# A mixture-of-experts stage whose work items may hold 320 tokens in place of 256, with the loop limits read into registers earlier

## The chip, the cores and the metric

The kernel runs on one core of a Trainium2 chip. The metric is the device time of one execution in microseconds (us), given as the median of three runs. In the profile PE is the matmul part of TensorE, PEld its weight loads, DVE is VectorE, ACT is ScalarE, POOL is GpSimd and SP is SyncE, which here only issues DMAs.

## What is computed

One transformer block on 1024 tokens (16 x 64) of width 1024: a windowed cross attention, an attention over heads, and a feed-forward part with routed experts. All the difference between the two kernels lies in the last part:

```python
scores = sigmoid(x @ gate_w)                      # 32 experts
# keep 2 of 4 groups, then the top 6 experts of each token
group_sizes = bincount(selected_experts, length=32)
g = ragged_dot(xs, w_gate, group_sizes)           # 1024 -> 704
u = ragged_dot(xs, w_up, group_sizes)
d = ragged_dot(silu(g) * u, w_down, group_sizes)  # 704 -> 1024
out = sum(d * weights) + shared expert (width 1408, seen by all tokens)
```

6144 (token, expert) pairs are spread over 32 experts, 114 to 307 to each, as the reference's routing gives them for its inputs. Two experts have more than 256 tokens: 282 and 307. None of the others has more than 236.

## The kernel before, in words

`program` runs the two attention parts, then `route`, then `experts`. Everything up to `experts` is one serial prefix; `experts` begins about 1747 us after the first instruction and lasts to the end.

**Routing.** `route` counts the tokens of each expert in tiles of 128 rows and cuts them into work items. An item is an expert and up to two tiles, so at most 256 tokens (`BLK`). An expert with an odd number of tiles gets an item of one tile first, and items of two after it. Each item has a class, the number of columns that its matmuls stream: 256, 240, ... 128 in steps of 16 (`CLASSES`, nine of them). Items are sorted by class, largest first. The table `bounds` holds where each class begins, `items` the expert and the tile numbers of each item. Each class loop runs at least once, so the first routed item runs as class 256, whatever it holds. All of this is one chain of small DVE instructions (L1384 to L1497), most of which wait for the one before (`link`). With these counts 282 becomes items of 128 and 154 tokens, 307 becomes 128 and 179.

**Items.** There are 42 items, numbered from 0 here: 8 of the shared expert (`SH_ITEMS`, two halves of its width, four blocks of 256 tokens each), and 34 routed ones. Every engine walks through all items in the same order (`each_item`, L1633): one loop over the shared items, then `NC + 1` reads of `bounds` into registers (`value_load`, L1637), then one loop for each class, whose body has that class's number of columns `n` as a constant.

**One item.** Its weights are 17 pieces of 128 x 1024 floats (`PIECES`: 11 of gate and up, `GU`, and 6 of down, `DC`), 512 KB each. SP loads a piece (L1648), ACT rounds it (L1790, `w_hi`), DVE subtracts to get the rest (L1732, `w_lo`). Tokens are split in the same way into hi and lo. A product of two split numbers is hi·hi + hi·lo + lo·hi. PE goes through the item like this (`body`, L1877 on):

- gate and up (`gate_up`): for each of 11 pieces 8 matmuls of the hi weights against hi and lo tokens at once, 2n columns, into two halves of a PSUM bank (L1853), and 8 of the lo weights against the hi tokens, n columns (L1855). ACT and DVE add the halves (L1808, L1753, L1814, L1757), apply Silu (L1811), multiply (L1762) and split the result (L1818, L1767).
- down (`down`): for each of 6 chunks, each tile of 128 tokens and each half of the 1024 outputs, three matmuls of 512 columns (L1868 to L1870), two for the last chunk (L1872, L1873), into banks 4 to 7. For two tiles this is 68 matmuls. Between the first chunks PE turns the next item's tokens (`turn_tokens`, L1840), 8 transposes to a tile.
- ACT and DVE scale the sums into `y` (L1829, L1780), and POOL adds them to the output by an indirect DMA.

**POOL's queue.** For item i, `columns(i)` reads each tile's number into a register (`item_field`, a `value_load`), and copies its row indices and weights from `tab` into `sidx` and `wcol` (L1696, L1697), two copies after one register read. PE may begin the down part of item i only after `columns(i)` (it waits for `s.cols`). Then POOL waits until PE has turned the tokens of item i+1, gathers those of i+2 (L1677, L1681), and scatters each tile's result (L1688), waiting for each scatter to land. In items 0 to 5 it also issues 8 small scatters of the routing table each (L1717), and ahead of `columns(6)` it loads the table that they made (L1722).

## Time and profile before

| what | value |
| --- | --- |
| three runs, median (lowest to highest) | 3622.82 us (3620.98 to 3629.08) |
| the profiled execution, its own time | 3616.26 us |
| its span, first to last instruction | 3614.6 us |
| mean granted TensorE clock, as a share of full speed | 0.952 |

The profile describes one execution. Its span lacks 1.7 us of that execution's own time, and it is 6.6 us faster than the median. A window such as 3266.02:3306.29 is a stretch in us from the start of the span. The windows used below each run from the first matmul of one item to the first of the next, so that the windows' lengths are what the items cost. Busy times of an engine in a window say how much of it the engine worked.

### The profile page before, as it was taken

What the parts mean: (1) busy time and instruction counts of PE and PEld (TensorE: products, weight loads), DVE (VectorE), ACT (ScalarE), POOL (GpSimd) and SP (SyncE); (2) the same over time, 40 slices, a digit from 0 to 9 for tenths busy, and PEclk for the clock granted to TensorE, in tenths of its full rate; (3) what the DMA queues carried; (4) which work ended last, traced back from release to release, by engine and by line L of the source; (5) the groups of instructions that cost most, each with busy time, mean ns of one, the idle gap of its engine ahead of it and who ended that gap; (6) DMA issues with size and microseconds to landing.
All of it is one profiled execution on the core that took longest, in us unless ns stands there. A gap on an engine that the chain in (4) does not pass through costs nothing.

```text
span 3614.6 us, 60834 instructions
## 1 busy us (share of the span) xinstructions
PE 3328.5 (92%) x19772; PEld 2918.7 (81%) x19772; DVE 2231.4 (62%) x3588; ACT 1652.0 (46%) x3032; POOL 752.6 (21%) x888
## 2 busy tenths in 40 slices
PE   7999997799696999988599999999999999999987
PEld 6788676688666999945488878888889999999976
DVE  4466523466434666512767767777777777777786
ACT  3233322233121343311466655556665666666675
POOL 0144100144101322111133311111111111122211
PEclk9999998899598999889799999999999999999998
DMA  2433332343034554243377767777778888888887
GB/s 98 156 124 112 101 117 102 100 126 102 27 114 139 159 160 142 84 165 122 134 232 233 226 204 230 236 240 242 243 241 251 260 257 261 268 271 263 291 290 255
DMA packets 233999, 666.57 MB, mean 184 GB/s; under 512 B 26960, under 2 KB 78576, under 8 KB 233872
## 3 DMA queue, kind: packets, MB, share of 16 engines
q1 hardware_dynamic: 197504, 549.92, 45.2%
q0 software_dynamic: 34256, 110.81, 12.6%
q10 hardware_dynamic: 2112, 4.19, 0.3%
q8 instruction: 74, 1.21, 0.1%
q14 instruction: 53, 0.43, 0.0%
HBM read 593.47 MB, written 71.45 MB: 184 GB/s over the span
## 4 chain that ended last, share of the span: by engine, by line
PE 44%; DMA 3%; issue 2%; DVE 1%; ACT 1%; POOL 0%; SPq 0%; DVEq 0%; POOLq 0%; ACTq 0%
PE bank L1853 17%; PE bank L1855 10%; PE bank L1868 5%; PE bank L1870 5%; PE bank L1869 5%; DMA raw<-in_e_w 2%; PE bank L1840 2%; PE bank L1873 1%; PE bank L1872 1%; DVE e_gu_lo L1732 0%; DMA out<-e_y,e_sidx 0%; ACT e_gu_hi L1790 0%; DVE e_dn_lo L1732 0%; POOL tmp_slots L1717 0%; ACT e_dn_hi L1790 0%
## 5 line engine op out<-in xcount | busy, mean ns | idle before, releaser
L1853 PE MATMUL bank<-e_xT,e_gu_hi 128*128 128x512 f32 (+8 forms) x3696 | 769.0, 350 | 15.9 <-DVE e_xT L1739 7.6
L1853 PEld LDWEIGHTS bank<-e_xT,e_gu_hi 128*128 128x128 f32 x3696 | 614.1, 189 | 64.5 <-issue 13.1
L1732 DVE TENSOR_TENSOR e_gu_lo<-raw,e_gu_hi 128x1024 fp32r<-128x1024 f32 x468 | 563.8, 1225 | 118.0 <-ACT e_gu_hi L1790 113.4
L1790 ACT ACTIVATE e_gu_hi<-raw 128x1024 fp32r<-128x1024 f32 x468 | 485.3, 1054 | 120.7 <-DMA raw<-in_e_w 83.4
L1855 PEld LDWEIGHTS bank<-e_xT,e_gu_lo 128*128 128x128 f32 x3696 | 481.6, 191 | 14.6
L1855 PE MATMUL bank<-e_xT,e_gu_lo 128*128 128x256 f32 (+8 forms) x3696 | 486.8, 275 | 0.0
L1732 DVE TENSOR_TENSOR e_dn_lo<-raw,e_dn_hi 128x1024 fp32r<-128x1024 f32 x252 | 308.8, 1226 | 88.6 <-ACT e_dn_hi L1790 82.7
L1868 PE MATMUL bank<-e_dn_hi,e_hT 128*128 128x512 f32 x780 | 317.1, 407 | 5.4 <-POOL e_wcol L1697 5.4
L1870 PE MATMUL bank<-e_dn_hi,e_hT 128*128 128x512 f32 x780 | 309.3, 396 | 0.0
L1869 PE MATMUL bank<-e_dn_lo,e_hT 128*128 128x512 f32 x780 | 308.9, 396 | 0.0
L1790 ACT ACTIVATE e_dn_hi<-raw 128x1024 fp32r<-128x1024 f32 x252 | 265.3, 1053 | 26.0 <-DMA raw<-in_e_w 25.8
L600 PE MATMUL bank<-a_wkvc,a_cT 128*128 128x256 f32 x1024 | 240.4, 385 | 1.9 <-DVEq L97 1.9
L1688 POOL DMA_INDIRECT out<-e_y,e_sidx x78 | 138.9, 1781 | 450.3 <-DVE e_y L1780 227.8
L600 PEld LDWEIGHTS bank<-a_wkvc,a_cT 128*128 128x128 f32 x1024 | 190.8, 192 | 25.2 <-issue 2.3
L932 POOL CAST h_w_hi<-h_raw 128x1024 fp32r<-128x1024 f32 x96 | 106.4, 1109 | 432.1 <-PE bank L1134 254.4
L1808 ACT ACTIVATE e_gl<-bank 128x256 f32<-128x256 f32 (+8 forms) x252 | 84.9, 337 | 217.9 <-PE bank L1855 217.8
L1677 POOL COPY e_gidx<-e_tab 128x1 int32 x88 | 50.0, 574 | 611.3 <-PE bank L1840 577.1
L1868 PEld LDWEIGHTS bank<-e_dn_hi,e_hT 128*128 128x128 f32 x780 | 148.1, 190 | 34.8 <-issue 4.0
L1870 PEld LDWEIGHTS bank<-e_dn_hi,e_hT 128*128 128x128 f32 x780 | 147.7, 189 | 34.6
L1869 PEld LDWEIGHTS bank<-e_dn_lo,e_hT 128*128 128x128 f32 x780 | 148.2, 190 | 29.2
L431 POOL TENSOR_TENSOR c_gap<-c_jbig,c_late 128x288 f32<-128x288 f32 x32 | 21.2, 662 | 658.9 <-DVE c_late L461 439.1
L1753 DVE TENSOR_TENSOR e_gs<-bank,e_gl 128x256 f32<-128x256 f32 (+8 forms) x252 | 91.7, 364 | 95.7 <-ACT e_gl L1808 92.3
(304 smaller groups left out, 6140.0 us busy)
## 6 DMA issues: line engine op xcount, KB each, us to landing
raw<-in_e_w SPq DMA_DIRECT2D x720, 512.0 KB, 4.5
h_raw<-in_heads_w SPq DMA_DIRECT2D x96, 512.0 KB, 4.0
a_cT<-in_ctxT SPq DMA_DIRECT2D x32, 1024.0 KB, 6.6
q_hw<-in_head_w SPq DMA_DIRECT2D x32, 512.0 KB, 3.5
m_raw<-in_wo SPq DMA_DIRECT2D x64, 256.0 KB, 2.7
tmp_kvr<-c_row SPq DMA_DIRECT2D x32, 384.0 KB, 7.3
q_x<-in_x SPq DMA_DIRECT2D x8, 512.0 KB, 3.5
m_wv<-in_head_v SPq DMA_DIRECT2D x32, 128.0 KB, 2.0
```

Of the source, the lines that this page charges most:

```text
L600: mm = pe.matmul(ps[LAT[i]][:, t * KVC:(t + 1) * KVC], cT[i][:, k, t * P:(t + 1) * P], wkvc[:, k, :], start=(k == 0), stop=(k == KC - 1))
L932: g.tensor_copy(w[j % HRING][0][:], raw[j % HRING][:]).then_inc(s.w_hi, 1)
L1688: q.indirect_dma_start(d.out[:, :], bass.IndirectOffsetOnAxis(ap=sidx[:, m:m + 1], axis=0), y[:, m, :], None, compute_op=ALU.add).then_inc ...
L1732: v.tensor_tensor(w_at(j)[1][:], raw_at(j)[:], w_at(j)[0][:], ALU.subtract).then_inc(s.w_lo, 1)
L1753: v.tensor_tensor(gs[0:r, 0:n], g_bank[0:r, 0:n], gl[0:r, 0:n], ALU.add).then_inc(s.g_sum, 1)
L1790: act.activation(w_at(j)[0][:], raw_at(j)[:], ACT.Copy).then_inc(s.w_hi, 1)
L1808: act.activation(gl[:, 0:n], ps[2 * (c % 2)][:, BLK:BLK + n], ACT.Copy).then_inc(s.g_half, 1)
L1853: pe.matmul(out[:, :, 0:n], w[0][:, k, :], xT[:, k, :, 0:n], start=(k == 0), stop=False)
L1855: mm = pe.matmul(out[:, 0, 0:n], w[1][:, k, :], xT[:, k, 0, 0:n], start=False, stop=(k == KC - 1))
L1868: pe.matmul(acc[:], hT[:, c, 0, cols], w[0][:, of_n], start=(c == 0), stop=False)
L1869: pe.matmul(acc[:], hT[:, c, 0, cols], w[1][:, of_n], start=False, stop=False)
L1870: pe.matmul(acc[:], hT[:, c, 1, cols], w[0][:, of_n], start=False, stop=False)
```

## The change

Items of a new class `WIDE` hold up to 320 tokens: two tiles of 128 and a third of 64 rows. The counts 282 and 307 become one item each, so there are 40 items. An expert's first item now takes up to 320 tokens if that finishes it, and 256 if not; there are no more one-tile items ahead of two-tile ones. In a wide item gate and up use three passes of 8 matmuls with 320 columns into one bank, so no halves have to be added. The down part runs on tiles 0 and 1 as before, and then once more over all 6 chunks for the third tile, into the banks of tile 0, after `y` of tile 0 has been taken. Each engine reads the class limits first thing (POOL after its first gather). The last shared item is a body of its own, because the third tile of the item after it has to be turned there.

```diff
-CLASSES = tuple(range(BLK, P - 1, -16))
+WIDE = 5 * P // 2
+REST = WIDE - BLK
+CLASSES = (WIDE,) + tuple(range(BLK, P - 1, -16))
@@ route @@
-                for j in range(2, T // P, 2):
-                    link(v.scalar_tensor_tensor(nblk[:], ntile[:], float(j), nblk[:], ALU.is_gt, ALU.add))
+                for j in range(1, T // BLK):
+                    link(v.scalar_tensor_tensor(nblk[:], cnt, float(j * BLK + REST), nblk[:], ALU.is_gt, ALU.add))
-                v.scalar_tensor_tensor(alone, nth, 0.0, i_odd, ALU.is_equal, ALU.mult)
-                link(v.scalar_tensor_tensor(off, nth, 2.0, i_odd, ALU.mult, ALU.subtract))
-                link(v.tensor_scalar(off, off, 0.0, None, ALU.max))
-                v.tensor_scalar(cap, alone, -float(P), float(BLK), ALU.mult, ALU.add)
-                v.scalar_tensor_tensor(rem, off, -float(P), i_cnt, ALU.mult, ALU.add)
+                link(v.tensor_scalar(off, nth, 2.0, None, ALU.mult))
+                link(v.scalar_tensor_tensor(rem, off, -float(P), i_cnt, ALU.mult, ALU.add))
+                v.tensor_scalar(pair, rem, float(P), None, ALU.is_gt)
+                v.tensor_scalar(pos, rem, float(BLK), None, ALU.is_gt)
+                link(v.tensor_scalar(three, rem, float(BLK + REST), None, ALU.is_le))
+                link(v.tensor_tensor(three, three, pos, ALU.mult))
+                v.tensor_scalar(cap, three, float(REST), float(BLK), ALU.mult, ALU.add)
...
+                link(v.scalar_tensor_tensor(f_t2, gap, 1.0, three, ALU.add, ALU.mult))
...
+                link(v.tensor_scalar(bounds[:, NC + 1:NC + 2], bounds[:, 1:2], float(SH_ITEMS), None, ALU.subtract))
@@ experts @@
-        def each_item(engine, body, first=0):
-            with engine.Fori(first, SH_ITEMS) as i:
-                body(i, BLK)
-            at_class = [engine.value_load(bounds[0:1, k:k + 1], min_val=SH_ITEMS, max_val=MAX_ITEMS) for k in range(NC + 1)]
-            for k, n in enumerate(CLASSES):
+        def class_bounds(engine):
+            return [engine.value_load(bounds[0:1, NC + 1:NC + 2], min_val=1, max_val=MAX_ITEMS)] + \
+                [engine.value_load(bounds[0:1, k:k + 1], min_val=SH_ITEMS, max_val=MAX_ITEMS) for k in range(1, NC + 1)]
+        def each_item(engine, body, at_class, first=0):
+            if first < SH_ITEMS - 1:
+                with engine.Fori(first, SH_ITEMS - 1) as i:
+                    body(i, BLK, None)
+            body(SH_ITEMS - 1, BLK, -1)
+            with engine.Fori(0, at_class[0]) as w:
+                body(w + SH_ITEMS, WIDE, w)
+            for k, n in enumerate(CLASSES[1:], 1):
                 with engine.Fori(at_class[k], at_class[k + 1]) as i:
-                    body(i, n)
+                    body(i, n, None)
@@ gpsimd @@
+                def pick(i, m, dst, k):
+                    t = item_field(q, 1 + m, i, 0, PAD_TILE)
+                    return q.tensor_copy(dst, tab[:, bass.ds(t, 1), k])
+                def gather_third(i, w):
+                    hold(q, s.x3_in, w * 16, s.gspare)
+                    hold(q, s.turned3, w * 2, s.gspare)
+                    pick(i, 2, gidx[:, 2:3], 0).then_inc(s.gcol3, 1)
+                    hold(q, s.gcol3, w + 1, s.gspare)
+                    fetch(i, 2, s.x3_in)
-                def columns(i):
-                    for m in range(2):
-                        t = item_field(q, 1 + m, i, 0, PAD_TILE)
-                        q.tensor_copy(sidx[:, m:m + 1], tab[:, bass.ds(t, 1), 0])
-                        cp = q.tensor_copy(wcol[:, m:m + 1].bitcast(I32), tab[:, bass.ds(t, 1), 1])
+                def columns(i, n):
+                    for m in range(3 if n == WIDE else 2):
+                        pick(i, m, sidx[:, m:m + 1], 0)
+                        cp = pick(i, m, wcol[:, m:m + 1].bitcast(I32), 1)
                     cp.then_inc(s.cols, 1)
-                def body(i, n):
-                    columns(i)
+                def body(i, n, w):
+                    columns(i, n)
                     after(i + 1)
                     hold(q, s.cols, i + 1, s.gspare)
-                    scatter(i, n)
+                    for m in tiles_of(n):
+                        scatter(i, m, w)
+                    if w is not None:
+                        gather_third(i + 2, w + 2)
+                    if n == WIDE:
+                        scatter(i, 2, w)
@@ vector @@
+                def hidden_wide(i, c, n):
+                    v.wait_ge(s.silu_done, i * DC + (c + 1))
+                    split_weights(i, 2 * c + LEAD)
...
+                    v.tensor_tensor(hs[0:r, 0:n], sg[0:r, 0:n], u, ALU.mult).then_inc(s.h_raw, 1)
+                    v.wait_ge(s.h_raw, i * DC + (c + 1))
+                    v.sem_inc(s.g_sum, 1)
+                    v.sem_inc(s.u_sum, 1)
@@ tensor @@
+                    if n == WIDE:
+                        for a, z in ((0, 0), (0, 1), (1, 0)):
+                            for k in range(KC):
+                                mm = pe.matmul(bank[:, 0:n], w[a][:, k, :], xT[:, k, z, 0:n], start=(a == 0 and z == 0 and k == 0),
+                                               stop=(a == 1 and k == KC - 1))
...
                     for c in range(2, DC):
                         down(i, c, tiles)
+                    if w is not None:
+                        turn_tokens(i + 1, 2, w + 1)
+                    if n == WIDE:
+                        pe.wait_ge(y_ready[0], i * 2 + 2)
+                        for c in range(DC):
+                            down(i, c, (2,))
+                    if w is not None:
+                        pe.wait_ge(s.xT3_lo, w * 2 + 4)
```

## Rows read from the trace of the kernel before

**Rows 1.** The page, busy time, share of the span and instructions of each engine.

```profile
PE 3328.5 (92%) x19772; PEld 2918.7 (81%) x19772; DVE 2231.4 (62%) x3588; ACT 1652.0 (46%) x3032; POOL 752.6 (21%) x888
```

**Rows 2.** The page's groups: one split of a down piece, one scatter of a tile.

```profile
L1732 DVE TENSOR_TENSOR e_dn_lo<-raw,e_dn_hi 128x1024 fp32r<-128x1024 f32 x252 | 308.8, 1226 | 88.6 <-ACT e_dn_hi L1790 82.7
...
L1688 POOL DMA_INDIRECT out<-e_y,e_sidx x78 | 138.9, 1781 | 450.3 <-DVE e_y L1780 227.8
```

**Rows 3.** Windows: items 1, 6, 7, 8, 25, 33, 39; length, busy times, clock, DMA.

```profile
1813.17:1861.62 48.45, 48.45 (x261) 41.45 (x260) 34.24 (x48) 30.71 (x49) 17.71 (x18) 1.00 0.75 228
2055.49:2109.58 54.09, 50.27 (x262) 42.65 (x260) 34.29 (x48) 30.91 (x49) 17.43 (x19) 0.97 0.71 218
2109.58:2161.07 51.49, 48.58 (x261) 41.25 (x260) 34.90 (x49) 31.17 (x49) 8.99 (x11) 1.00 0.68 208
2161.07:2211.14 50.07, 50.07 (x260) 42.85 (x261) 33.50 (x46) 27.71 (x46) 5.07 (x9) 0.97 0.70 213
2932.47:2975.29 42.82, 42.82 (x261) 39.74 (x260) 32.12 (x48) 26.32 (x47) 6.77 (x10) 1.00 0.84 260
3266.02:3306.29 40.27, 40.27 (x261) 37.20 (x260) 30.57 (x48) 25.97 (x47) 9.75 (x10) 1.00 0.86 268
...
3490.41:3526.07 35.66, 30.89 (x226) 28.20 (x227) 28.64 (x47) 24.29 (x45) 6.68 (x9) 1.00 0.88 294
```

**Rows 4.** The chain that ended last, first two hi passes of item 33: start, us, what.

```profile
3266.18 1.18 PE bank L1853 x8
...
3268.21 1.21 PE bank L1853 x8
```

**Rows 5.** The same chain, in item 33's down part.

```profile
3295.35 0.87 PE bank L1840 x8
...
3297.15 0.23 PE bank L1869
```

**Rows 6.** PE's waits from 1764 to 2220: total us, times, longest.

```profile
PE bank L1868 <- POOL e_wcol L1697: 3.8, 1, 3.8
PE bank L1853 <- issue: 2.9, 1, 2.9
PE bank L1853 <- DVE e_xT L1739: 1.5, 1, 1.5
```

**Rows 7.** Timeline of DVE in the routing, two linked instructions in a row.

```profile
1733.47 0.15 DVE L1463 TENSOR_SCALAR r_work<-r_work 128x1 f32<-128x1 f32 x1
1733.66 0.16 DVE L1464 SCALAR_TENSOR_TENSOR r_work<-r_of_i,r_work 128x1 f32<-128x1 f32 x1
```

**Rows 8.** Timeline of POOL, the copies of `columns(7)`.

```profile
2126.35 0.18 POOL L1696 COPY e_sidx<-e_tab 128x1 int32 x1 [6.78 <-issue]
2126.48 0.18 POOL L1697 COPY e_wcol<-e_tab 128x1 int32 x1
2127.24 0.18 POOL L1696 COPY e_sidx<-e_tab 128x1 int32 x1 [0.58 <-issue]
```

**Rows 9.** Timeline, last copy of `columns` and first down matmul, items 1, 34, 36, 39.

```profile
1842.47 0.39 POOL L1697 COPY e_wcol<-e_tab 128x1 int32 x1
...
1844.08 0.39 PE L1868 MATMUL bank<-e_dn_hi,e_hT 128*128 128x512 f32 x1
...
3327.84 0.18 POOL L1697 COPY e_wcol<-e_tab 128x1 int32 x1
...
3328.99 0.44 PE L1868 MATMUL bank<-e_dn_hi,e_hT 128*128 128x512 f32 x1
...
3407.50 0.18 POOL L1697 COPY e_wcol<-e_tab 128x1 int32 x1
...
3407.95 0.53 PE L1868 MATMUL bank<-e_dn_hi,e_hT 128*128 128x512 f32 x1 [1.59 <-POOL e_wcol L1697]
...
3509.91 0.26 POOL L1697 COPY e_wcol<-e_tab 128x1 int32 x1
...
3512.29 0.45 PE L1868 MATMUL bank<-e_dn_hi,e_hT 128*128 128x512 f32 x1
```

More of the change, by code:

```diff
@@ L1262, in route @@
         icum = sb("icum", [P, E])
-        of_e = sb("of_e", [P, 6, E])
-        number, base, cnt, ibase, odd, one = (of_e[:, k, :] for k in range(6))
+        of_e = sb("of_e", [P, 5, E])
+        number, base, cnt, ibase, one = (of_e[:, k, :] for k in range(5))
         mine_e = sb("mine_e", [P, E])
-        picked = sb("picked", [P, 6, E])
-        of_i = sb("of_i", [P, 6])
+        picked = sb("picked", [P, 5, E])
+        of_i = sb("of_i", [P, 5])
         known = sb("known", [P, KNOWN])
@@ L1458, in _ @@
                 link(v.tensor_scalar(gap, f_t0, 1.0, None, ALU.add))
+                link(v.scalar_tensor_tensor(f_t2, gap, 1.0, three, ALU.add, ALU.mult))
                 v.tensor_scalar(over[:], k_over, rem, None, ALU.is_lt)
[L1460 to L1461 removed]
+                link(v.tensor_tensor(f_t1, gap, pair, ALU.mult))
                 link(v.tensor_reduce(kind, over[:], AX.X, ALU.add))
@@ L1573, in _ @@
                 pe.wait_ge(s.pe_step, 6)
-                for f in range(3):
+                for f in range(4):
                     mm = pe.matmul(ps[3][:, f * P:(f + 1) * P], spread[:, f, :], place[:], start=True, stop=True)
@@ L1663, in body @@
                         load(follows, j)
-                each_item(sp, body)
+                each_item(sp, body, at_class)
             @block.gpsimd
@@ L1723, in _ @@
                 q.wait_ge(s.tab_in, 32)
-                end = each_item(q, body, SH_ITEMS - 2)
-                q.wait_ge(s.x_in, end * 32 + 64)
+                body(SH_ITEMS - 2, BLK, -2)
+                each_item(q, body, at_class, SH_ITEMS - 1)
+                q.wait_ge(s.x_in, at_class[NC] * 32 + 64)
+                q.wait_ge(s.x3_in, at_class[0] * 16 + 16)
             @block.vector
             def _(v):
+                at_class = class_bounds(v)
                 def split_weights(i, j):
@@ L1777, in body, with take_y @@
                     v.wait_ge(s.cols, i + 1)
-                    for m in range(2 if n > P else 1):
-                        v.wait_ge(acc_done[m], i * 2 + 2)
-                        v.tensor_scalar(y[:, m, 512:D], ps[4 + 2 * m + 1][:], wcol[:, m:m + 1], None, ALU.mult)\
-                            .then_inc(y_ready[m], 1)
-                each_item(v, body)
+                    def take_y(m, count, bank):
+                        v.wait_ge(acc_done[m], count)
+                        v.tensor_scalar(y[0:rows_in(m), m, 512:D], bank[0:rows_in(m)], wcol[0:rows_in(m), m:m + 1], None, ALU.mult).then_inc(y_ready[m], 1)
+                    for m in tiles_of(n):
+                        take_y(m, i * 2 + 2, ps[4 + 2 * m + 1])
+                    if w is not None:
+                        split_tokens(i + 1, 2, w + 1)
+                    if n == WIDE:
+                        take_y(2, w * 2 + 2, ps[5])
+                each_item(v, body, at_class)
             @block.scalar
             def _(act):
+                at_class = class_bounds(act)
                 def split_weights(i, j):
@@ L1891, in body @@
                         down(i, c, tiles)
-                each_item(pe, body)
+                    if w is not None:
+                        turn_tokens(i + 1, 2, w + 1)
+                    if n == WIDE:
+                        pe.wait_ge(y_ready[0], i * 2 + 2)
+                        for c in range(DC):
+                            down(i, c, (2,))
+                    if w is not None:
+                        pe.wait_ge(s.xT3_lo, w * 2 + 4)
+                each_item(pe, body, at_class)
 def program(nc, d, stages="ahrm"):
@@ L1932, in program @@
             with ExitStack() as m:
-                items = m.enter_context(nc.sbuf_tensor("items", [P, 3, P], I32))
-                bounds = m.enter_context(nc.sbuf_tensor("bounds", [P, NC + 1], I32))
+                items = m.enter_context(nc.sbuf_tensor("items", [P, 4, P], I32))
+                bounds = m.enter_context(nc.sbuf_tensor("bounds", [P, NC + 2], I32))
                 idx = m.enter_context(nc.sbuf_tensor("idx", [P, TT, TOP], I32))
@@ L1994, in laid_out @@
     rows = [np.where(shared, at_i // (SH_ITEMS // SHARED), 0)]
-    rows += [np.where(shared, 2 * at_i + m, PAD_TILE) for m in range(2)]
+    rows += [np.where(shared, 2 * at_i + m, PAD_TILE) for m in range(2)] + [np.full(P, PAD_TILE)]
     row = cat([CLASSES[1:], np.arange(NC) - P, np.arange(SHARED, NE)] + rows + [at_i])
```

230 lines of the change are left out of this document (138 added, 92 removed).

## The prediction

> **What bounds the kernel now.** The page's busy times come first: PE works 92% of the span, DVE 62%, ACT 46% [rows 1]. So I ask for each item whether PE ever stops, and what it costs. The windows from item to item show it [rows 3]: in items 1, 25 and 33 PE is busy for the whole window, and the length is PE's own work. In item 39, of class 128, PE is busy 30.89 of 35.66 us while the DMA engines stand at 0.88 and move 294 GB/s: a small item needs all 17 pieces for few columns, and there its weights decide. Items 6 to 8 are longer than item 1's 48.45 us, at the same number of columns, by 5.6, 3.0 and 1.6 us.
>
> How many items there are: 252 splits of down pieces, six to an item, make 42; 78 scatters mean 36 items of two tiles and 6 of one [rows 2]. The reference's counts say which of them hold 282 and 307 tokens: classes 128 and 160 (154 tokens), 128 and 192 (179 tokens).
>
> **Part 1, four items become two.** The kernel loses one item of class 192 (item 25: 42.82 us), one of class 160 (item 33: 40.27) and two of class 128 (item 39: 35.66 each) [rows 3], in sum 154.4 us. For the small ones I take a late item, because four of that class stay and run in the same weight-bound state; two fewer shorten that stretch at its steady price.
>
> A wide item's gate and up is 11 pieces of three passes of 8 matmuls with 320 columns. Item 33 streams just such passes (2 x 160 columns): 1.18 us for the first, which follows matmuls of 512 columns, and 1.21 for the second, which follows the short lo pass [rows 4]. All neighbours of a wide pass are long, so I take 1.18: 33 x 1.18 = 38.9 us; with 1.21 it would be 39.9. Down for tiles 0 and 1 stays at 68 matmuls of 0.23 us and 16 transposes at 0.87 per 8 [rows 5], 15.6 + 1.7 = 17.4 us. The third tile adds 5 x 6 + 4 = 34 matmuls, 7.8 us: they stream 512 output columns though the tile has only 64 rows. It also adds 8 transposes of the next item's third tile, 0.9 us. That is 65.0 us for an item, 130.0 for two. Net: 130.0 - 154.4 = **-24.4 us**. PE streams no fewer down columns and 768 more in gate and up (2 x 320 for 128 + 160 + 128 + 192, in 24 passes' matmuls per item). What is saved is two sets of weights, the second item's short matmuls, and padding.
>
> The passes' pace is the largest number here. The Trainium skill, "TensorE: Matmul & The Clock Gate", Back-to-back issue gap, gives N / 2.4 + 2.5 ns for a lone matmul, so 136 ns for 320 columns and 1.09 us for a pass; with it the sum would be another 6 us lower. The row of 1.18 has weight loads between the matmuls, as the wide item has, and I go by it.
>
> Waits within a wide item that I put at nothing: the wait for `y` of tile 0 ahead of the third tile is covered by the last 4 matmuls of tile 1 and the transposes, 0.9 + 0.9 us, against a scaling by DVE of under 1 us that starts when tile 0 ends. If it is late, PE stands for the difference, twice. The release of the gate banks moves from the sum to the product, but PE works 7 us on the other pair before it needs one. The split of the third tile at the item's end is covered by the 7.8 us of matmuls. More work on ACT and DVE does not arise: two splits of 17 pieces fall away.
>
> **Part 2, limits in registers.** PE waits 2.9 us once for "issue", nothing that the profile shows [rows 6], between items 7 and 8. There stand the ten register reads and the first class loop. Then item 8 runs at a granted clock of 0.97 in the mean and takes 50.07 us where item 1 takes 48.45 [rows 3]; I put these 1.6 us to the lower level (1.2 in place of 2.4 GHz) that follows the stop. Read at the start, where PE stands for the first tokens anyway, eleven reads at 0.3 us each are hidden on PE, ACT, DVE and SP; POOL reads them while its first gather is under way. **-4.5 us.** The cover at the start is that wait for the gathered tokens; without it the 3 us would come back there.
>
> **Part 3, the third tile ahead of item 8.** Item 7 has no work behind the third tile's transposes. PE pays 0.9 us for them, then waits for ACT and DVE to split them. The nearest row is PE's 1.5 us wait for the same split at the first item, with tiles twice as wide [rows 6]; I take 1.1 for half the width. **+2.0 us**; if this stop also lowers the clock, 1.6 more, which I leave to the range.
>
> **Part 4, routing.** Three more linked instructions for the fields, one for the limits, one fewer short one: a linked step takes 0.19 us [rows 7]. With wider copies **+0.8 us**.
>
> **Part 5, POOL's columns.** `pick` reads the register anew for each copy, so `columns` has four reads where it had two. Two copies after one read start 0.13 us apart, with a read between them 0.76 [rows 8]: 0.63 us for each, 1.3 for each item. Who waits: PE's down part. Item 6 waited 3.8 us for these very copies [rows 6], so +1.3. In item 34 the last copy ends 1.0 us before PE needs it, in item 36 PE already waits for it, in item 39 there are 2.1 us, in item 1 there are 1.2 [rows 9]. So the two class-160 items that stay lose about 0.3 each, the class-144 item and the first of class 128 about 1.2 each, all the others nothing: **+4.3 us** with item 6. Bounds: nothing, if the reads run ahead of the copies, as they may in items 1 to 5, whose four copies follow POOL's long issue work; 10, if a read takes twice the time. The third scatter takes POOL 1.8 us [rows 2] and its landing, the third gather about as much; a wide item is 16 us longer than item 1, and I take both as covered by that.
>
> **Sum:** -24.4 - 4.5 + 2.0 + 0.8 + 4.3 = -21.8 us. Against the profiled execution's own 3616.26 us that is 3594.5. The median of the runs stands 6.6 us above that execution, and I expect the same of the new kernel: 3622.8 - 21.8 = **3601.0 us**, 0.6% faster. A measurement of this kernel can tell about 0.2%, 7.2 us, from no change.
>
> **Rivals.**
> - *A, the stop between loops is not the reads.* If the 2.9 us are the jump into code that has not run yet, they stay, and the new seams (into the lone item 7, and from the wide loop to class 256) each bring one with its 1.6 us: 3 x 4.5 = 13.5 us over my forecast, 3614.5 us. For it: the stop stands at a seam. Against it: the class loops are such jumps too, eight more of them, and PE's waits name no second stop of this kind up to item 9 [rows 6], nor does a window of a routed item longer than its PE work [rows 3]. The Trainium skill, "Runtime: NRT & Kernel Launch", Instruction fetch mechanics, says that a taken branch to a page outside the current window must fetch it and stall, so by that rule more copies of the body cost time. The trace agrees only in this one place.
> - *B, POOL becomes the bound (slower).* Place: `columns`, in the first five shared items and from class 160 down, where the margins are 0 to 2.1 us [rows 9]. If a read cost 2.2 us in place of 0.63, as next to DVE's steady work it might, columns would come 4.4 us later and the stalls would be 3.2 (item 1), 4 x 2.3 (items 2 to 5, with item 39's margin), 4.4 (item 6), 2 x 3.4, 4.4, 4.4 and 3 x 2.3: 39 us in place of 4.3, so 3636 us. It eats the whole gain from 3.4 us for each item on. Against it: 0.63 is what the row has, with DVE at work beside it.
> - *C, the weight-bound tail keeps its length.* If the removed small items only exposed PE time, the two are worth PE's 30.89 us each in place of 35.66: 9.5 us less gain, 3610.5. Against it: DMA at 0.88 counts pieces, and 34 of them are gone.
>
> **Chances:** forecast 0.72, A 0.12, B 0.06, C 0.10. A ends 8 us below before, on the edge, so I count half of it as no change; B is slower; C and the forecast are faster. Faster 0.86, no change 0.08, slower 0.06. Range: the forecast with no POOL cost, no routing cost and no wait in part 3 is 3594.8, and with a faster pass as low as 3592; upwards it takes in C and A to 3615, which also holds a lowered clock or two at 1.6 us. So 3592 to 3615.
>
> **What would show it.** 40 items: 240 splits of down pieces and 78 scatters (the third tiles come in for the one-tile items). Two items of 65 us in the windows, with hi and lo passes of 1.18 us. No "issue" wait of PE behind item 7, but a wait of about 1 us for the third tile's split. Copies of `columns` 0.76 us apart, and PE waits for `e_wcol` in the class 144 and 128 items. If the wide items take 70 us or more, PE has waits inside them that I do not see. If every class seam shows a stop, A is right; if PE's waits for `e_wcol` exceed 20 us, B. Below 3592 or above 3615 some term is missing.

## The result and the profile after

The changed kernel takes 3590.7 us (median of 4 runs, 3587.1 to 3594.6) beside 3621.9 us for the kernel before on the same chip (4 runs, 3616.2 to 3629.1): ratio 0.9916 [0.9898 to 0.9935], so 31 us or 0.9% less. The forecast was 3601.0 in a range of 3592 to 3615. The sign was right, the gain was put too low, and the median lies 1.3 us below the range.

The profiled execution of the changed kernel took 3593.84 us of its own time, at a mean granted clock of 0.952. From one profiled execution to the other the time fell by 22.4 us (3616.26 to 3593.84), where the sum said 21.8; the medians fell by 31. Both comparisons are used below, and they do not say the same.

The page, with the lines that answer to [rows 1, 2]:

```profile
PE 3314.1 (92%) x19590; PEld 2902.8 (81%) x19590; DVE 2174.8 (61%) x3482; ACT 1601.2 (45%) x2926; POOL 758.6 (21%) x884
...
L1782 DVE TENSOR_TENSOR e_dn_lo<-raw,e_dn_hi 128x1024 fp32r<-128x1024 f32 x240 | 294.2, 1226 | 101.4 <-ACT e_dn_hi L1870 95.6
...
L1730 POOL DMA_INDIRECT out<-e_y,e_sidx x78 | 134.4, 1723 | 428.7 <-DMA out<-e_y,e_sidx 209.6
```

240 splits of down pieces are 40 items, and there are still 78 scatters. PE's busy time fell by only 14 us: the wide items carry the same tokens, and part of what was removed was time in which PE stood waiting.

Windows from the first matmul of one item to the first of the next, as in [rows 3]: items 1, 6, 7, 8, 9, 10, 34 and the last.

```profile
1815.89:1864.36 48.47, 48.47 (x262) 41.45 (x261) 34.24 (x48) 30.67 (x49) 17.17 (x18) 1.00 0.74 226
2058.22:2113.24 55.02, 50.12 (x261) 42.56 (x260) 34.36 (x48) 30.90 (x49) 16.70 (x19) 0.97 0.70 212
2113.24:2163.96 50.72, 49.50 (x269) 42.20 (x268) 35.73 (x51) 29.41 (x49) 11.75 (x13) 1.00 0.76 236
2163.96:2229.01 65.05, 65.05 (x390) 58.74 (x391) 30.65 (x37) 26.06 (x38) 9.01 (x15) 1.00 0.63 196
2229.01:2293.96 64.95, 64.95 (x391) 58.62 (x390) 31.46 (x38) 26.46 (x39) 11.00 (x15) 1.00 0.59 182
2293.96:2342.42 48.46, 48.46 (x261) 41.44 (x260) 34.11 (x47) 28.10 (x47) 10.07 (x12) 1.00 0.65 202
...
3353.87:3396.51 42.64, 40.48 (x261) 37.27 (x260) 30.66 (x48) 26.00 (x47) 9.17 (x10) 1.00 0.87 279
...
3541.30:3592.23 50.93, 33.46 (x226) 31.01 (x226) 32.37 (x50) 26.01 (x47) 9.68 (x10) 0.80 0.74 239
```

The two wide items take 65.05 and 64.95 us with PE busy throughout. Behind them the first item of class 256 takes 48.46 us at full clock, where it took 50.07 at 0.97 [rows 3]. Item 7 has its 2.3 us above 48.47 from the third tile. The last item takes 50.93 us with PE busy for 33.46: nothing follows it that would cover its own weights, its scaling and its scatter.

The chain that ended last, inside the first wide item (start, us, what): the last 21 matmuls of gate and up, 147 ns each, the transposes of the next item's third tile, and the first down matmul of this item's third tile.

```profile
2199.86 3.08 PE bank L1966 x21
...
2220.50 0.87 PE bank L1952 x8
2221.37 0.23 PE bank L1986
```

PE's waits from 1740 to 2330 us (total, times, longest) answer to [rows 6]:

```profile
PE bank L1952 <- DMA e_x<-tmp_xn,e_gidx: 20.9, 1, 20.9
PE bank L1986 <- POOL e_wcol L1708: 4.9, 1, 4.9
PE bank L1971 <- DVE e_xT L1792: 1.5, 1, 1.5
PE bank L1966 <- DVE e_xT L1792: 1.2, 1, 1.2
```

The "issue" wait of 2.9 us is gone. The wait of 20.9 us is the one for the first gathered tokens, behind which the reads of the limits now stand; in the kernel before the same wait is 20.7 us. From the end of the routing to the first gate matmul it takes 18.4 us in the mean of three profiles of the changed kernel and 18.2 in three of before, so the reads cost next to nothing there. The wait of 1.2 us at L1966, a gate matmul of a wide item, is the third tile's split. POOL's timeline for the copies of `columns(8)` shows the reads in front of each copy (start, us), as [rows 8] did for two:

```profile
2181.66 0.19 POOL L1708 COPY e_sidx<-e_tab 128x1 int32 x1
2181.80 0.18 POOL L1708 COPY e_wcol<-e_tab 128x1 int32 x1
2182.56 0.19 POOL L1708 COPY e_sidx<-e_tab 128x1 int32 x1 [0.57 <-issue]
2183.24 0.18 POOL L1708 COPY e_wcol<-e_tab 128x1 int32 x1 [0.50 <-issue]
```

The second and third copy start 0.76 us apart, the third and fourth 0.68. The first two start 0.14 us apart: the first copy stood behind POOL's issue of a gather (2180.47 to 2181.64), and the read for the second ran in that time (2181.10 to 2181.63). A wide item has six such copies; four are shown.

### The profile page after: what moved, and what is told of

Read it like the earlier page. It is cut to its first block and busy times, and to the rows that moved or that the text cites. A ratio compares the mean times of both kernels' runs of the same rounds, so it can differ in the third digit from the quotient of the medians.

```text
span 3592.2 us, 60087 instructions
## 1 busy us (share of the span) xinstructions
PE 3314.1 (92%) x19590; PEld 2902.8 (81%) x19590; DVE 2174.8 (61%) x3482; ACT 1601.2 (45%) x2926; POOL 758.6 (21%) x884
## 5 line engine op out<-in xcount | busy, mean ns | idle before, releaser
L1971 PE MATMUL bank<-e_xT,e_gu_hi 128*128 128x512 f32 (+8 forms) x3344 | 710.2, 354 | 8.2 <-DVE e_xT L1792 4.5
L1782 DVE TENSOR_TENSOR e_gu_lo<-raw,e_gu_hi 128x1024 fp32r<-128x1024 f32 x446 | 537.0, 1224 | 131.9 <-ACT e_gu_hi L1870 127.5
L1971 PEld LDWEIGHTS bank<-e_xT,e_gu_hi 128*128 128x128 f32 x3344 | 563.6, 189 | 55.3 <-issue 5.8
L1973 PEld LDWEIGHTS bank<-e_xT,e_gu_lo 128*128 128x128 f32 x3344 | 436.2, 191 | 14.5
L1973 PE MATMUL bank<-e_xT,e_gu_lo 128*128 128x256 f32 (+8 forms) x3344 | 440.6, 274 | 0.0
L1986 PE MATMUL bank<-e_dn_hi,e_hT 128*128 128x512 f32 (+1 forms) x780 | 317.4, 407 | 10.0 <-POOL e_wcol L1708 7.9
L1988 PE MATMUL bank<-e_dn_hi,e_hT 128*128 128x512 f32 (+1 forms) x780 | 309.5, 397 | 0.0
L1987 PE MATMUL bank<-e_dn_lo,e_hT 128*128 128x512 f32 (+1 forms) x780 | 309.1, 396 | 0.0
L1870 ACT ACTIVATE e_dn_hi<-raw 128x1024 fp32r<-128x1024 f32 x240 | 252.6, 1052 | 37.8 <-DMA raw<-in_e_w 24.4
L1986 PEld LDWEIGHTS bank<-e_dn_hi,e_hT 128*128 128x128 f32 (+1 forms) x780 | 147.1, 189 | 40.5 <-DVE e_dn_lo L1782 5.3
L1988 PEld LDWEIGHTS bank<-e_dn_hi,e_hT 128*128 128x128 f32 (+1 forms) x780 | 146.8, 188 | 35.8
L1987 PEld LDWEIGHTS bank<-e_dn_lo,e_hT 128*128 128x128 f32 (+1 forms) x780 | 147.4, 189 | 30.3
L428 POOL DMA_INDIRECT c_kvg<-tmp_kvr,c_gidx x128 | 132.8, 1038 | 57.9 <-issue 31.5
```

The lines of the kernel that those rows point to most:

```text
L428: g.indirect_dma_start(kvg[k][:, m, :], None, kvr[k // 2][:, :], bass.IndirectOffsetOnAxis(ap=gidx[:, k, m:m + 1], axis=0)).then_inc(g_in[ ...
L1782: v.tensor_tensor(w_at(j)[1][:], raw_at(j)[:], w_at(j)[0][:], ALU.subtract).then_inc(s.w_lo, 1)
L1870: act.activation(w_at(j)[0][:], raw_at(j)[:], ACT.Copy).then_inc(s.w_hi, 1)
L1971: pe.matmul(out[:, :, 0:n], w[0][:, k, :], xT[:, k, :, 0:n], start=(k == 0), stop=False)
L1973: mm = pe.matmul(out[:, 0, 0:n], w[1][:, k, :], xT[:, k, 0, 0:n], start=False, stop=(k == KC - 1))
L1986: pe.matmul(acc, hT[:, c, 0, cols], w[0][:, of_n], start=(c == 0), stop=False)
```

## The experiments

Below, "routed" is the part of a profile's span from the first gate matmul of the shared expert's first item to the end. What lies ahead of that, the same code in every kernel but for 0.6 us of routing and the place of the reads, varied from 1758.8 to 1771.9 us between profiles. The routed parts can therefore be compared more finely than the times, though each is one execution.

**Both kernels once more.** *c_before* and *c_after* are unchanged copies.

> The kernel before, unchanged, timed against itself. Theory S (the change is worth what the trace adds up to, about 22 us, and the rest of the measured 31 us is the spread from one execution to the next in the part that both kernels share): the executions of one and the same kernel differ by 5 us or more, the ratio is 1.000 within 0.2%, and a second profile differs from the first in the part before the experts, not in the items. Theory M (the routed part before has executions that cost more than the one profiled): the prefix of the second profile agrees within 1 us and items 0 to 41 are longer in sum.

> The changed kernel, unchanged, in more rounds. Theory S: ratio 0.9935 to 0.9945 (20 to 23 us less than before), when enough executions are averaged. Theory M: ratio 0.991 again, 30 us or more less.

*c_before*: 3620.02 us, ratio 1.0001 [0.9992 to 1.001]; routed 1857.0. *c_after*: 3590.99 beside 3620.17, so 29.2 us less, ratio 0.9912 [0.9899 to 0.9926]; routed 1827.3. The first measurement stands. The profile of *c_before* in windows, items 6 and 41 (the last):

```profile
2051.79:2109.06 57.27, 50.69 (x261) 42.99 (x260) 34.32 (x48) 30.91 (x49) 17.69 (x19) 0.94 0.64 202
...
3562.51:3617.93 55.42, 32.44 (x226) 29.71 (x226) 32.49 (x50) 25.88 (x47) 7.59 (x10) 0.83 0.66 216
```

The same kernel that took 54.09 us for item 6 [rows 3] takes 57.27 here, and PE's wait for `e_wcol` is 6.6 us, not 3.8. So one profile doesn't give that wait: the code is the same, and POOL's copies come when the routing table that they read has landed (in the profile of before POOL stands 2.9 us for it ahead of the first copy).

**Another pair of copies**, on two other chips:

> The changed kernel once more, for the spread of the routed part (from the first gate matmul to the end): 1826.8 and 1827.3 us in two profiles so far. If its waits for columns are a fixed cost of the added reads, this one lies between 1825 and 1829; if they come from how the DMAs fall, it can lie anywhere from 1818 to 1832.

> The kernel before once more, for the spread of its routed part: 1850.0 and 1857.0 us in two profiles so far, the difference in item 6 (54.1 and 57.3) and in the last items. The profile that my sum stood on may have been one of its short executions; if so this one lies above 1852. If it lies at 1850 or below, that profile was typical, and the 7 us that my sum lacks are not there.

*after_b*: 3594.05 beside 3623.23, again 29.2 us less, ratio 0.9921 [0.9908 to 0.9933]; routed 1825.8. *before_b*: 3619.51, ratio 0.9992 [0.9983 to 1.0001]; routed 1857.0. Three profiles of before now have routed parts of 1850.0, 1857.0 and 1857.0, three of after 1826.8, 1827.3 and 1825.8. The one that the prediction was made from is the shortest of its kind, by 7 us.

**POOL's register reads.** *one_read* brings the single read per tile back:

```diff
-                        pick(i, m, sidx[:, m:m + 1], 0)
-                        cp = pick(i, m, wcol[:, m:m + 1].bitcast(I32), 1)
+                        t = item_field(q, 1 + m, i, 0, PAD_TILE)
+                        q.tensor_copy(sidx[:, m:m + 1], tab[:, bass.ds(t, 1), 0])
+                        cp = q.tensor_copy(wcol[:, m:m + 1].bitcast(I32), tab[:, bass.ds(t, 1), 1])
```

> The changed kernel with one register read for two copies in columns, as before the change. If the extra reads cost what I worked out, it is 3 to 5 us faster than the changed kernel, PE's wait for e_wcol in item 6 falls from 4.9 to about 3.8 us and its wait in the class 128 and 160 items by 1.2 us each. Rival: the reads run ahead of the copies or the weights decide there anyway, then only item 6 changes, by 1 us.

> One register read for two copies, once more, on the same chip as after_b. With my price of the reads (4 us) its median is 3 to 5 us below after_b. If the reads cost nothing on the mean, as the first pair of medians said (3592.3 and 3591.0), the two are within 2 us.

*more_reads* adds an unused read in front of each `pick`, which doubles them:

```diff
+                        item_field(q, 1 + m, i, 0, PAD_TILE)
                         pick(i, m, sidx[:, m:m + 1], 0)
+                        item_field(q, 1 + m, i, 0, PAD_TILE)
                         cp = pick(i, m, wcol[:, m:m + 1].bitcast(I32), 1)
```

> The changed kernel with eight register reads in columns in place of four (four without use). At 0.63 us each columns ends 2.5 us later. If columns is what PE waits for at those places, item 6 is 2.5 us longer than the changed kernel's and items 33 to 36 lose 1.5 to 2.5 each, in sum 8 to 12 us. Rival: the weights decide there and the reads run ahead, 3 us or less.

*one_read* took 3592.26 (0.9923 [0.9909 to 0.9936]; routed 1822.2), *one_read_b* 3593.76 (0.992 [0.9907 to 0.9933]; routed 1823.8). Against the copies of the same call (3590.99 and 3594.05) the times say +1.3 and -0.3 us: they can't tell. The expected 3 to 5 us do not show in them. The routed parts are 3.6 us shorter than the mean of the changed kernel's three (1823.0 beside 1826.6), and in both profiles PE has no wait ahead of its down part in items 33 to 35. The window of item 35 in *c_after* and, below it, in *one_read_b* (in *after_b* it took 40.6 us, in the first profile 39.1, where item 34 had the wait):

```profile
3392.51:3437.45 44.94, 41.78 (x262) 37.92 (x261) 30.43 (x48) 25.73 (x47) 9.54 (x10) 0.92 0.81 261
```

```profile
3397.82:3436.98 39.16, 39.16 (x261) 35.99 (x260) 30.25 (x48) 25.68 (x47) 8.39 (x10) 1.00 0.86 277
```

*more_reads* took 3608.09 (0.9959 [0.9946 to 0.9972]), 14 us more than *after_b*; routed 1846.3. Its windows of items 6, 28 and 35, and POOL's timeline:

```profile
2057.86:2118.27 60.41, 51.25 (x261) 43.37 (x260) 34.26 (x48) 30.88 (x49) 17.69 (x19) 0.92 0.63 194
...
3111.14:3156.53 45.39, 43.39 (x261) 39.72 (x260) 31.41 (x48) 26.47 (x47) 9.29 (x10) 0.96 0.82 258
...
3410.42:3453.55 43.13, 40.87 (x261) 37.22 (x260) 30.34 (x48) 25.80 (x47) 9.17 (x10) 0.96 0.83 262
```

```profile
2096.45 0.18 POOL L1708 COPY e_sidx<-e_tab 128x1 int32 x1 [1.02 <-issue]
2097.67 0.18 POOL L1708 COPY e_wcol<-e_tab 128x1 int32 x1 [1.04 <-issue]
```

The copies are now 1.22 us apart, and most items from 28 on, which had margin before, wait. What the reads do to POOL can be read item by item: the last copy of `columns` ends 2.7 to 2.8 us after the scatter ahead of it has landed in the kernel before, 3.6 to 4.1 us in the changed one, 2.8 in *one_read* and *one_read_b*, and 5.9 in *more_reads* (medians over the items from number 11 on, by profile). The margins of [rows 9] are real: the reads of the change use them up, and once they are used every read counts.

The waits that they cause are not all under POOL's name. In item 34 of the changed kernel the profile puts PE's 2.16 us down to the split of the hidden values. POOL's and DVE's timelines, with PE's first down matmul:

```profile
3364.22 2.05 POOL L1730 DMA_INDIRECT out<-e_y,e_sidx  x1 [7.88 <-DMA out<-e_y,e_sidx]
...
3375.88 1.04 POOL L1708 COPY e_sidx<-e_tab 128x1 int32 x1 [9.60 <-issue]
...
3377.98 0.67 POOL L1708 COPY e_wcol<-e_tab 128x1 int32 x1 [0.47 <-issue]
3378.52 0.32 DVE L1838 TENSOR_TENSOR e_hT<-e_hs,e_hT 128x160 fp32r<-128x160 f32 x1
...
3378.89 0.47 PE L1986 MATMUL bank<-e_dn_hi,e_hT 128*128 128x512 f32 x1 [2.16 <-DVE e_hT L1838]
```

That split is the item's fifth, and the first down matmul needs only the first, which had ended 18 us before; its weights had been ready for 10 us. POOL's last copy ended at 3378.65, 0.24 us before PE began, and 0.2 to 0.3 us (0.4 in three cases) is also the distance wherever the profile names `e_wcol`. So these are waits for the columns too, and a split that happened to end in between got the name. All eight waits for `e_hT` in *more_reads*, 13.7 us in sum, are of this kind, and *one_read* and *no_cols* (below) have none. Counted so, PE waits for columns in the items from 11 on for 5.1, 5.6 and 1.3 us in the three profiles of the changed kernel, 1.6, 0.8 and 2.3 in those of before, 0.5 and 0.9 with the single read.

**The wait for the columns.** DVE and ACT wait for the columns themselves before they scale `y`, so PE's own wait can go without a race. *before_no_cols* and *no_cols* take it out of either kernel (*no_cols* has the single read too):

```diff
-                    pe.wait_ge(s.cols, i + 1)
```

> The kernel before without PE's wait for columns; PE still waits for the hidden values, which ACT and DVE make only after they have taken the last item's sums from the banks. If item 6's wait (3.8 us in one profile, 6.6 in the other) is a plain stop of PE, 6 to 9 us less than before. Rival: the scaling of item 6 then waits for the columns and PE waits for the scaling, no gain.

> The changed kernel with one register read for two copies and without PE's wait for columns. Expected 5 to 8 us less than the changed kernel (item 6 back to 48.5 us, no stop in items 33 to 36 from POOL). If the changed kernel's remaining advantage over my sum came from a shorter wait for columns than before's, the distance between this and before_no_cols is 24 to 26 us, less than the 29 between the two originals; if not, it stays 29.

*before_no_cols*: 3611.92 beside 3620.69, but a ratio of 0.9992 [0.998 to 1.0003], since the runs of before in this call reach from 3605.1 to 3623.8: its time tells no gain for certain. Routed it is 1845.2, 9.5 us under the mean of before. *no_cols*: 3583.13, ratio 0.9909 [0.9891 to 0.9927]; routed 1816.0. Items 6 and 7 of *no_cols*:

```profile
2058.49:2106.96 48.47, 48.47 (x262) 41.46 (x260) 34.11 (x48) 30.66 (x49) 17.89 (x19) 1.00 0.72 228
2106.96:2157.68 50.72, 49.49 (x269) 42.21 (x268) 35.74 (x51) 29.27 (x49) 11.12 (x13) 1.00 0.74 243
```

Item 6 is 48.47 us, as item 1. With this wait out of both, the change is worth 29.2 us of routed part and 28.8 us between the medians, as with it: its gain does not lie in POOL's queue. *no_cols* has the lowest median of all. Its routed part is 10.6 us shorter than the changed kernel's mean; the two did not run on one chip, and their ratios to before overlap, so as a whole time the advantage is likely but not settled.

**The third tile's wait.** *all_three* is *no_cols* with the third tile's transposes ahead of the last two down chunks, and its split ahead of `take_y` on ACT and DVE; PE's part of the edit:

```diff
                     for c in range(2, DC):
+                        if w is not None and c == 4:
+                            turn_tokens(i + 1, 2, w + 1)
                         down(i, c, tiles)
-                    if w is not None:
-                        turn_tokens(i + 1, 2, w + 1)
```

> no_cols, and the third tile turned two chunks earlier, split ahead of the scaling. Item 7 then ends without the 1.2 us wait: 49.4 us in place of 50.7. Wide items may gain a wait of up to 0.5 us for the scaling of tile 0, since the transposes no longer cover it. Net 1 us less than no_cols, below what the timing tells; the windows decide.

3584.95 (0.9916 [0.9898 to 0.9934]), routed 1814.5. Item 7:

```profile
2108.15:2157.49 49.34, 49.34 (x270) 42.28 (x269) 34.77 (x50) 28.85 (x49) 9.38 (x12) 1.00 0.76 239
```

The wait is gone and item 7 is 1.4 us shorter; what stays, 0.87 us, is the transposes' own time. The wide items take 65.1 us each. In the time of the whole it can't be seen.

**Where the limits are read.** *before_early* is the kernel before with `at_class = class_bounds(engine)` first in each engine (POOL after its first gather). *late_bounds* and *mid_bounds* are the changed kernel with the reads taken from each engine's start and put behind and ahead of the lone item 7; the lines that come in:

```diff
             body(SH_ITEMS - 1, BLK, -1)
+            at_class = class_bounds(engine)
             with engine.Fori(0, at_class[0]) as w:
```

```diff
+            at_class = class_bounds(engine)
             body(SH_ITEMS - 1, BLK, -1)
             with engine.Fori(0, at_class[0]) as w:
```

> The kernel before with part 2 alone: the limits read first thing in each engine's program. My sum's price: the 2.9 us stop behind item 7 and the lower clock behind it go, 4.5 us less than before (ratio 0.9988). Rival, from the 9.1 us that the reads took when put back into the changed kernel: they cost the kernel before more than its one profile showed, 8 us or more less. Rival A: the stop stays, ratio 1.000.

> The changed kernel with the limits read between the last shared item and the wide loop, as before the change. My theory: the stop of 2.9 us of PE for no visible reason is back in that place, beside or in place of the 1.2 us wait for the third tile, and a lower clock for a few us behind it: 2 to 4.5 us slower than the changed kernel. Rival A (the stop is the jump into new code): no difference.

> The changed kernel with the limits read ahead of the last shared item, where PE has just issued a long row of matmuls and waits for nothing. If PE's reads overlap the matmuls that it has already queued, the stop is about 3 us as in the kernel before, not the 9.1 us of late_bounds, where the wait for the third tile had emptied the queue first: item 6 about 3 us longer, item 7 about 1.6 longer for the lower clock, 4 to 5 us over the changed kernel. Rival: eleven reads in the middle of the DMA traffic cost 9 us wherever they stand, 9 us over or more.

*before_early*: 3616.89 beside 3620.69, ratio 0.9994 [0.998 to 1.0007], so its time can't tell 4.5 us from nothing; routed 1850.7. Its windows can. Items 7 and 8:

```profile
2114.92:2163.39 48.47, 48.47 (x261) 41.46 (x260) 34.11 (x48) 30.73 (x49) 8.11 (x10) 1.00 0.68 211
2163.39:2211.85 48.46, 48.46 (x261) 41.44 (x260) 34.17 (x48) 28.10 (x47) 6.77 (x10) 1.00 0.71 227
```

The whole stop and the lower clock behind it are gone: 3.0 and 1.6 us against [rows 3], in a kernel that has the old seams.

*late_bounds*: 3604.04 (0.9955 [0.9941 to 0.9969]), 13 us above *c_after* where 2 to 4.5 were expected; routed 1834.6, 8.0 above the changed kernel's mean. Items 7 and 8, and PE's waits:

```profile
2120.47:2179.03 58.56, 49.45 (x269) 42.19 (x268) 35.76 (x51) 29.27 (x49) 12.48 (x13) 0.96 0.71 221
2179.03:2246.53 67.50, 67.50 (x391) 61.17 (x391) 30.65 (x37) 26.03 (x38) 10.18 (x15) 0.96 0.53 172
```

```profile
PE bank L1963 <- issue: 9.1, 1, 9.1
```

*mid_bounds*: 3595.0 (0.9934 [0.9916 to 0.9952]), routed 1834.2. Its median is only 1 us above *after_b* on the same chip, where 4 to 5 were expected, with runs from 3588.5 to 3610.5: the time does not tell, and part of its longer routed part is item 6, whose wait for the table varies anyway. Items 6 and 7, and PE's waits:

```profile
2049.68:2110.41 60.73, 50.68 (x261) 42.66 (x260) 35.05 (x49) 31.32 (x49) 19.30 (x20) 0.94 0.64 196
2110.41:2162.72 52.31, 51.08 (x269) 43.61 (x269) 34.84 (x49) 29.10 (x48) 10.06 (x12) 0.97 0.71 225
```

```profile
PE bank L1983 <- POOL e_wcol L1709: 6.7, 1, 6.7
PE bank L1968 <- issue: 3.3, 1, 3.3
```

The same eleven reads stop PE for 9.1 us behind item 7 and for 3.3 us ahead of it. No view of the profile lists register instructions, but the traces hold them with their times. Those of PE's sequencer, the part that hands it its instructions:

| kernel | reads | start and end of the reads | one read | last matmul before ends | next matmul starts | stop |
| --- | --- | --- | --- | --- | --- | --- |
| before | 10 | 2154.05 to 2160.71 | 0.67 us | 2158.16 | 2161.07 | 2.9 us |
| *mid_bounds* | 11 | 2102.97 to 2110.25 | 0.66 us | 2107.08 | 2110.41 | 3.3 us |
| *late_bounds* | 11 | 2170.83 to 2178.67 | 0.71 us | 2169.91 | 2179.03 | 9.1 us |

So a read costs PE about 0.7 us everywhere. In the first two the sequencer had run ahead, and about 4 us of the reads passed while the matmuls that it had handed over were still running. Behind item 7 it had to wait for the third tile's split, which ended at 2170.79; by then nothing was left to run, and every read stood open.

**Is the last item shorter because fewer small ones come before it?** *cut_256* cuts the experts at 256 tokens, as before, within the changed code. It has 42 items again, and its first routed item, of class 240, runs as a wide one:

```diff
-                    link(v.scalar_tensor_tensor(nblk[:], cnt, float(j * BLK + REST), nblk[:], ALU.is_gt, ALU.add))
+                    link(v.scalar_tensor_tensor(nblk[:], cnt, float(j * BLK), nblk[:], ALU.is_gt, ALU.add))
-                link(v.tensor_scalar(three, rem, float(BLK + REST), None, ALU.is_le))
+                link(v.tensor_scalar(three, rem, float(BLK), None, ALU.is_le))
```

> The changed kernel with its routing set to cut at 256: 282 becomes items of 256 and 26 tokens, 307 of 256 and 51, so there are 42 items, six of class 128. No item is wide by its tokens, but the wide loop runs once all the same, with a class-240 item in it. By the windows: two items of class 256 (48.5) and two small ones (35.7 each) for two wide ones (65.0), and 16.5 more for the one that runs as wide with 320 columns (65.0 for 48.5): 38.4 + 16.5, so 55 us over the changed kernel, near 3646. If the last item is longer in the kernel before (52.4 to 56.5 us) than in the changed one (49.8 to 51.5) because six small items stand at the end in place of four, it is over 52 here and the distance is 57 or more; if that comes from something else in the old program, it is 50 to 51.5 here and the distance 55.

3647.94 (1.0074 [1.006 to 1.0088]), routed 1880.9: 54 to 57 us above the changed kernel, as expected (55), so without the wide cut the new code is slower than before. Its last item, number 41:

```profile
3596.47:3647.85 51.38, 32.22 (x226) 29.65 (x226) 32.62 (x50) 25.91 (x47) 9.18 (x10) 0.85 0.72 236
```

It is 51.4 us with all the small items in place. In all profiles of the old program, with its variants, the last item took 52.4 to 56.5 us, in all of the new one 49.8 to 51.5. So the shorter end goes with the program and not with the number of small items. The ends of the chains that ended last, *before_b* and then *cut_256*:

```profile
3601.86 6.81 DMA raw<-in_e_w
...
3612.53 1.62 POOL out L1688
```

```profile
3629.64 3.96 DMA raw<-in_e_w
...
3637.45 1.60 POOL out L1730
```

In the last item the scaling of `y` is queued behind the splits of gate pieces of an item that does not follow. Their last load takes 6.8 us in one and 4.0 in the other, and the scatter starts behind it. That is not the whole difference: in the first profile of before the last load takes 4.2 us and its last item still 52.8. From the start of the last item to its scatter before takes 43.3 us and the changed kernel 40.8, and from there to the end 10.9 and 9.9 (means of three profiles).

## Why the prediction was right or wrong

| term | forecast | measured, mean of three profiles of each kernel |
| --- | --- | --- |
| part 1, items replaced | 154.4 to 130.0 = -24.4 | two items of 65.0 in place of 42.8, 40.3 and 2 x 36.4: 155.9 to 130.0 = -25.9 |
| parts 2 and 3, items 7 and first of class 256 | -2.5 | -0.74 and -1.61 = -2.35 |
| part 4, routing | +0.8 | +0.64 (17.66 to 18.30 us from the first count of items to the table's last line) |
| part 5, item 6 | +1.3 | +0.6 |
| part 5, items of class 160 to 128 but the last | +3.0 | +3.6, all in classes 160 and 144; class 128 stands in part 1 |
| last item | none | 54.2 to 50.6 = -3.6 |
| items of class 240 | none | -0.5 |
| sum | -21.8 | -27.5 (routed 1854.7 to 1826.6 = -28.1, with routing: -27.4) |

**Part 1** held: 65.0 us was the forecast for a wide item, and it takes 65.05 to 65.1 for the first and 64.95 to 65.1 for the second in every profile at full clock. Going by the row of 1.18 us was right. The Trainium skill, "TensorE: Matmul & The Clock Gate", Back-to-back issue gap, would have given 136 ns for a lone matmul of 320 columns and 62 us for the item; the page itself says that this formula has no room for a weight load in front of each matmul and under-counts at small sizes. The trace does not agree with the formula: 33 passes in 65.05 - 17.4 - 7.8 - 0.9 = 39.0 us are 148 ns a matmul. The two small items were worth 36.4 us each and not 35.66: the five of class 128 ahead of the last took 177.7 us, the three that stay 104.9. Item 39 was a fair pick (the mean of the five is 35.5), but the first of the class is the shortest, 33.3 to 33.9 us, and stays; what goes are later ones. The 768 more columns that the forecast names are those of one gate or up piece, of which an item has eleven; the sum does not use them.

**Part 2** held in its price, and *before_early* shows it alone: no stop, no lower clock, in unchanged seams. That the stop is the reads is shown by moving them in three ways. "Eleven reads at 0.3 us each" was wrong: a read takes 0.7 us, and 0.3 is what was left of it behind the queued matmuls. It did no harm only because PE waits for the first tokens until 1760.3 and its reads end at 1755.7. What the forecast did not have is what they would cost in the new order: items 7 and 8 together are 10.3 us longer, so the early read is worth 8 to 13 us in the changed kernel (routed part and medians), not 4.5; the comparison with before could never show that.

**Part 3** held: 1.2 us of wait where 1.1 was put, 0.87 us of transposes where 0.9 was. The clock did not fall (1.00 in item 7).

**Part 4** held to 0.2 us.

**Part 5** held in its mechanism: the copies are 0.68 to 0.76 us apart, `columns` ends 0.8 to 1.3 us later in the late items where 1.3 was put, and PE waits for it there. The reading of where was rough: the items that wait change from profile to profile (34 and 36; 33, 35 and 36; 35), because `columns` starts when the scatter ahead of it has landed (at 3374.4 for item 34), and that time moves by more than the margins. The first item of class 128 waits in before as well. Two profiled waits of the changed kernel belong together here, as shown above:

```profile
PE bank L1986 <- POOL e_wcol L1708: 7.9, 2, 4.9
PE bank L1986 <- DVE e_hT L1838: 2.2, 1, 2.2
```

Part of the +3.6 is a term left out: the clock behind such a stop. Item 35 of *c_after* stands 3.2 us and is 5.8 us longer than in *one_read_b*, at a granted clock of 0.92. Item 6's +0.6 can't be told from its own spread, 54.1 to 57.3 us in the kernel before and 54.5 to 57.8 in the changed one.

**What failed** is first the step from the sum to the time: "The median of the runs stands 6.6 us above that execution, and I expect the same of the new kernel". The offset is no property of the program. In the profiles of before the profiled execution stands 6.6 us below, 0.5 below and 5.7 above its median, in those of the changed kernel 3.1, 2.9 and 0.0 above. The one that the sum was made from was a short execution, its routed part 7 us under the two others: its item 6 had 3.8 us of wait where *c_before* had 6.6 (and *before_b* 3.9), and its last item took 52.8 us where the two others took 55.4 and 54.5. That the sum of -21.8 meets the -22.4 between the first two profiles is luck: against three profiles of each kernel, -27.5, it lacks 5.7 us.

The largest part of these 5.7 is the second failing, a missing term: nothing was said of the last item, and it gave 3.6 us. Part 1 lacks 1.5, and the rest is under 1 us for each term. Why the old program's last item is longer was not settled. *cut_256* excludes the number of small items; the place of the code, of the third tile's buffers and of POOL's work are left, and none of them was tried. The medians fell by 29.2 to 31.2 us, 2 to 4 more than the profiles account for; that remainder is open, and one profile of each is too few for it. The third failing is the range, which had bounds for the terms but no allowance for how far one execution stands from another, some 4 us either way. With the sum at -27.5 the same step would have given 3595.3, inside the range. The chances do not quite add up either: by their own rule (half of A, C and the forecast) faster is 0.88, not 0.86.

**Rival A** falls: neither the changed kernel nor *before_early* has an "issue" stop at any seam, and in the kernel before the first matmul behind the seam starts 0.36 us after the last read. The Trainium skill, "Runtime: NRT & Kernel Launch", Instruction fetch mechanics, says that a taken branch out of the current window stalls for the fetch. The trace shows no such stall: in the routed part PE's sequencer starts its next instruction within 0.06 us of every branch, 42 of them in before and 39 in the changed kernel. **Rival B** did not decide, and no run shows a read of 2.2 us, but *more_reads* shows that its mechanism is there: at 1.22 us between the copies it costs 14 us more, half of the gain. **Rival C** falls: the small items were worth 36.4 us each, not 30.9.

## What to carry to other kernels

Add up an edit against the mean of several executions, not one, and look at the last item by itself: no work behind it covers its stalls. Put register reads where an engine has a full queue of work in front of it, or where it stands anyway; the same eleven reads cost 3.3 or 9.1 us by their place, and the visible stop divided by their number is not the price of one. When an edit makes a helper that reads a register for each operand, compare the margin of the engine that waits with the count of reads. When the profile names a releaser for a wait, count which of its instructions the waiting one really needs: here the named split was the fifth, and the first was enough.

## What the runs showed that was not expected

- Reads of ten or eleven registers take PE's sequencer 6.7 to 7.8 us, but stop PE for 2.9 us (before), 3.3 us (*mid_bounds*) or 9.1 us (*late_bounds*), by how many matmuls it has been handed ahead of them.
- The prefix of unchanged code took from 1758.8 to 1771.9 us in the profiles. It follows the time spent at the lower granted clock: 300 us of it in the shortest (*mid_bounds*), 335 us in the longest (*late_bounds*). A difference of a few us between single executions of this kernel says nothing.
- The wait of item 6 for the routing table varied from 3.3 to 9.2 us between kernels; taking PE's own wait out removes it whole (48.47 us in *before_no_cols* and *no_cols*), as DVE and ACT wait for the columns themselves.
- Items of class 240 took 46.83 us in some profiles and 46.52 in others, with no wait that the profile shows. The cause is open.
